# Layer 1 visits of a two-layer graph network: no clearings by POOL, and gathers that wait for more recent sums

**Profile.** The page is one execution under the profiler, slowest core; times in us unless marked ns, Lnnn a source line. Parts: engine busy times, 40 slices in busy tenths (PEclk is TensorE's granted clock), DMA queues, the critical chain, the costliest instruction groups (busy, mean ns, idle before and its releaser), DMA issues. The chain is left out here.

```text
span 3759.3 us, 48731 instructions
## 1 busy us (share of the span) xinstructions
PE 2757.1 (73%) x12850; PEld 2205.8 (59%) x12850; DVE 2491.6 (66%) x5847; ACT 1554.9 (41%) x5077; POOL 2304.0 (61%) x2271
## 2 busy tenths in 40 slices
PE   4577666777777546646888887888888753999983
PEld 4444444456666445535766666666666552999962
DVE  6468888789999886556766565665655567444438
ACT  6882000079999632134433333333333242333334
POOL 0477778777777504574777777777777620565520
PEclk8788787799999857868866666666666655999985
DMA  5333333334443343622444444444444734222234
GB/s 152 104 105 96 88 87 87 92 109 115 115 114 112 86 103 112 143 69 83 126 126 123 124 124 122 126 123 124 126 122 125 94 126 134 66 72 71 71 103 146
DMA packets 220768, 408.51 MB, mean 109 GB/s; under 512 B 51598, under 2 KB 134545, under 8 KB 220371
## 3 DMA queue, kind: packets, MB, share of 16 engines
q0 software_dynamic: 102192, 279.12, 28.3%
q1 hardware_dynamic: 118308, 126.27, 11.0%
HBM read 342.96 MB, written 62.28 MB: 108 GB/s over the span
## 5 line engine op out<-in xcount | busy, mean ns | idle before, releaser
L534 POOL DMA_INDIRECT arena<-h_table,arena x1712 | 1729.5, 1010 | 578.7 <-issue 463.5
L548 DVE TENSOR_TENSOR arena<-arena,ps 128x260 f32 (+1 forms) x1712 | 717.4, 419 | 346.9 <-PE ps L1216 138.3
L2201 PE MATMUL ps<-arena 128*128 128x260 f32 x1760 | 715.6, 571 | 211.0 <-DVE arena L548 207.1
L2201 PEld LDWEIGHTS ps<-arena 128*128 128x128 f32 x1760 | 476.5, 288 | 403.9 <-DVE arena L548 251.8
L1216 PE MATMUL ps<-arena 128*128 128x256 f32 x1664 | 509.8, 427 | 190.0 <-DVE arena L884 105.3
L1216 PEld LDWEIGHTS ps<-arena 128*128 128x128 f32 x1664 | 314.1, 209 | 312.8 <-DVE arena L884 193.7
L717 ACT ACTIVATE arena<-arena 128x112 f16<-128x112 f16 x1568 | 444.8, 377 | 17.7 <-DVE arena L983 17.7
L2068 ACT ACTIVATE ps<-arena 128x32 f32<-128x32 f32 x110 | 22.1, 201 | 809.1 <-DVE arena L2124 809.1
L2183 PEld LDWEIGHTS ps<-arena 128*128 128x128 f32 x1760 | 310.2, 265 | 15.1 <-issue 4.5
L2183 PE MATMUL ps<-arena 128*128 x1760 | 295.6, 305 | 4.3 <-issue 4.3
L884 DVE TENSOR_SCALAR arena<-arena 128x128 f32<-128x128 f32 x832 | 289.7, 349 | 0.4
(11 more groups left out here) (521 smaller groups left out, 4478.3 us busy)
## 6 DMA issues: line engine op xcount, KB each, us to landing
arena<-visit_lanes SPq DMA_DIRECT2D x110, 256.0 KB, 3.6
arena<-h_table,arena POOLq DMA_INDIRECT x1712
arena<-in_L_ffn_w SPq DMA_DIRECT2D x32, 512.0 KB, 7.2
xn_table<-arena SPq DMA_DIRECT2D x14, 896.0 KB, 4.1
slot_out<-arena SPq DMA_DIRECT2D x21, 512.0 KB, 3.8
arena<-y_rows SPq DMA_DIRECT2D x12, 896.0 KB, 9.5
h_table<-arena SPq DMA_DIRECT2D x7, 924.0 KB, 4.4
h_table<-arena SPq DMA_DIRECT2D x7, 896.0 KB, 4.2
```

What stands on the lines that cost most here:

```text
L534: pool.indirect_dma_start(slot[:, 0:width], None, table, bass.IndirectOffsetOnAxis(ap=idx, axis=0)).then_inc(done, 16)
L548: dve.tensor_tensor(to, to, bank(b, width), ALU.add).then_inc(gnn_add, 1)
L2201: pe.matmul(bank(sum_bank(g * U + u), ACC_W), hot[:, g % 3, u, :], rows[r][:, u, 0:ACC_W], start=True, stop=True).then_inc(gnn_ps, 1)
```

**Timings so far.**

| | before |
|---|---|
| median of 3 runs | 3751.77 us (3749.29 to 3756.17) |
| profiled execution, its own time | 3761.06 us |
| its span in the trace | 3759.3 us |
| busy PE / PEld | 73% / 59% |
| busy DVE / ACT / POOL | 66% / 41% / 61% |
| mean granted TensorE clock | 0.78 of full speed |
| layer 1 visits in the span | from about 1788 to 3015 us |

**Task.**

```
h = (xn @ W).reshape(n, 4, 64)
h_l, h_r = (a_l * h).sum(-1), (a_r * h).sum(-1)
e = leaky(h_l[row] + h_r[col], 0.2)
ex = exp(e - segment_max(e, row)[row])
msg = (ex / segment_sum(ex, row)[row])[:, :, None] * h[col]
out = segment_sum(msg, row)
```

**Modification.** POOL no longer clears `v_w`. The wait in front of every four gathers asks for more: at visit n it waits until n - 20 sums are done (`LEAD` = 24 visits, less `HALF_U`), where it asked for n - 28. It begins at n = 24, in the fourth group, where it began at n = 32. The wait on `mx_ps` for the first four groups stays.

```diff
+        LEAD = (R - 1) * U
...
                     if n % HALF_U == 0:
-                        if n >= R * U:
-                            pool.wait_ge(gnn_ps, n + (SUMS_BEFORE + HALF_U))
-                        elif n % U == 0 and r:
+                        if n >= LEAD:
+                            pool.wait_ge(gnn_ps, n - LEAD + (SUMS_BEFORE + R * U + HALF_U))
+                        if n < R * U and n % U == 0 and r:
                             pool.wait_ge(mx_ps, -(-r * SLOT_W // (B * D)))
                         pool.sem_inc(dma_turn, 1)
-                        if n and n % U == 0:
-                            G.then(pool.memset(v_w, 0.0))
                     gather_row(pool, rows[r][:, u, :], ROW1, v_idx[:, n:n + 1], h1_table, rows_done[r])
```

**Outcome.** Faster: a run takes 1.6% less time than it did.

| | before | after |
|---|---|---|
| median of 4 runs each | 3751.44 us (3749.29 to 3756.17) | 3691.53 us (3687.85 to 3694.45) |
| ratio to before | | 0.9838, 95% interval 0.9821 to 0.9855 |
| profiled execution, its own time | 3761.06 us | 3691.60 us |
| span | 3759.3 us | 3689.9 us |

The change makes the kernel 60 us faster; the forecast was 78.6. The time, 3691.5 us, is inside the range of 3664 to 3700, and 18 us above the 3673 predicted. It lies outside the 3664 to 3684 that the sum alone gave.

A forecast was written before the change was run, and what follows sets the result against it. POOL's chain of gathers was taken to bound the layer 1 visits. Clearings removed, 88.0 us, less 9.4 us of new wait at G3 gave 78.6 us off the median 3751.8: 3673 us, range 3664 to 3700.

The forecast's parts named there:

- the sum alone: Whole kernel: gain of 78.6 us off the median, 3673 us, widened to 3664 to 3684 for single gathers and the clock.
- Which engine sets the pace: Even stretch of layer 1: POOL's own chain of gathers sets the pace, 10.93 us a group; DVE, PE and ACT wait.
- 10.10: Layer 1 visits: the new pace in us a group, 10.93 - 0.83, with PE and DVE able to go well below.
- the 24% that PE needs at the higher level: PE in layer 1: needs 24% at the higher clock level for a pace of 10.10 us, and has 36%.
- A group's start then costs 1.25 us between gathers, not 2.08: 0.83 us a group: POOL at each group's start: removing the clearing saves 0.83 us, 88.0 us over 106 clearings.
- The 0.06 us a group: POOL's even stretch: difference between 10.87 us from steps and 10.93 measured, put down to slightly longer gathers here and there.
- gathers grow longer: POOL's layer 1 gathers: a shifted phase against DVE adds 1.8 us a group, 3863 us; chance 0.02.
- The new wait costs its start and nothing in the middle: POOL's wait on sums: 9.4 us before G3, shifting its start 6.9 us; nothing later, with some 13 us of slack.
- The end stays as it is: From G106 to the last score: slow transfers set the pace, and the 56.64 us stay unchanged.
- a granted clock of 0.68 or more: PE in layer 1: sign that the forecast is right, less idle time keeping or raising the mean clock of 0.68.
- the rivals in which PE sets the pace: Layer 1: PE held at 1.2 GHz, 3771 us, chance 0.03; or PE pacing some of the time, 3704 us, 0.08.
- PE setting the pace at times: Layer 1: PE sets 10.1 to 10.7 us a group some of the time; 3704 us at 10.4; chance 0.08.

The follow-up runs named there:

- the last experiment: The kernel before (clearings, 28 back) with the lane number of DVE's comparison read from PSUM, against the kernel before: 3751.7 us, ratio 0.9988.

**Why the prediction came out as it did.**

**Which engine sets the pace: right.** POOL does, before and after. DVE waits for every landing in both. With no gather held the pace is 10.02 us, at which DVE still waits 1.7 us a group (164.9 us, 96 times, from 1880 to 2840 us), so 10.10 was no limit of PE or DVE either. One comparison in the forecast was uneven: the 24% that PE needs at the higher level is a share of its work, and the 36% beside it a share of the time. As a share of the time it is 24% x 7.06 / 10.10, some 17%, so the margin was wider than stated.

**"A group's start then costs 1.25 us between gathers, not 2.08: 0.83 us a group": right for the gap, mis-sized as a gain per group.** The clearings took 86.5 us of gaps between G3 and G106 with them, 0.84 us a group, and cost 88 us by the last experiment. The pace fell by 0.685 us a group and not 0.83, since the fourth gather grew by 0.23 us in the mean, of which 0.08 came back in the others. This is the term that was off: the forecast took the gathers' length as given when their place against DVE moved. The 0.06 us a group that it put down to "gathers that take a little longer here and there" was the same thing at work: gathers above 0.95 us have 6.5 us of excess between G3 and G106, and they are mostly third ones that ran beside the comparison. With the same clearings and the lane number in PSUM that excess is 0.6 us.

**The rival "gathers grow longer": dismissed for a wrong reason.** It was priced as all eight gathers at layer 0's mean and given 0.02. It came true for one gather of eight, and the sign that was named for it came: a mean of 975 ns, above 957. The argument against it was that the phase between POOL and DVE changes in the visits anyway. It hardly does: DVE is released by POOL's landing, so the phase is nearly the same in group after group, and anything that is added to POOL between landing and gather, or taken away, moves it in all of them. The earlier trace rows show it for one group. The Trainium skill's rule on the shared port (SBUF — State Buffer, "Who interferes with whom") stood beside this rival, and "DVE's operations stay the same" was no answer to it, for what counts is when they run.

**The new wait costs its start and nothing in the middle: right.** 7.3 us against 6.9. POOL is idle for 10.55 us in front of G3; less the gap of 0.3 that is a wait of 10.25 us, where 9.4 and at most 10 were forecast, since POOL was ready 0.45 us earlier and the sums 0.4 us later. In the middle no wait is longer than 0.3 us.

**The end stays as it is: right,** 56.6 and 56.5 us.

**PE's clock: right.** 0.73 in the even stretch where it was 0.68: "a granted clock of 0.68 or more" was forecast. The reason given with it, less idle time, is not what the rows show. PE's busy share fell, from 877.3 of 1060 us to 793.0 of 980, while it did the same work per group in shorter groups. The Trainium skill's rule (TensorE: Matmul & The Clock Gate, "What's actually happening") is that sustained activity releases the slow clock; whether the denser work is what raised it here, no run separates. Neither of the rivals in which PE sets the pace came.

**The sum.** 88.0 - 9.4 = 78.6 us forecast; by the trace 86.5 us of gaps, less 15.9 of longer gathers and 7.3 at the start, and 0.2 gained at the end: 63.5 us; by the medians 59.9, with an interval of 54 to 67.

**The range: partly luck.** The time fell inside it because room had been left for another case, PE setting the pace at times, and that case did not come. The case that came had been priced at 3863 us.

**What to carry to other kernels.**

When one engine waits for another in each round, their phase is fixed, and an instruction that seems only to fill time can be what sets it: before taking it out, look at what each remaining instruction will then run beside. A POOL that issues indirect gathers one right behind the other was slowed here by a DVE `tensor_tensor` of two SBUF operands and by a `tensor_scalar` that began at the wrong moment; one operand in PSUM removed this at the price of a longer DVE operation (1.22 us, not 0.75). And a kernel whose time does not follow the size of such a filler in proportion (half of it: 12 us, the rest: 54 us) hints at a phase.

**What the runs showed of the hardware.**

- An indirect gather of 0.95 us on POOL and a DVE operation can hold each other, and the one that began first goes on. A `tensor_scalar` that began 0.10 us or more ahead of the gather: the gather ended 0.81 us after it. One that began from 0.09 us ahead to 0.46 us behind: no delay unless it ran past 0.83 us, then the gather ended 0.12 us after it. One that began 0.47 to 0.69 us behind: DVE's operation took up to 1.00 us in place of 0.75.
- The `tensor_scalar` (bf16 to f32, 1024 elements, 0.75 us) holds the gather in both ways. A `tensor_tensor` of two SBUF operands (1.22 us) was seen to hold it in the first way only. The same `tensor_tensor` with one operand in PSUM, 1.22 us too, holds it in neither, in 103 of 103 groups.
- A DVE memset of PSUM columns right ahead of the `tensor_scalar` made the harmless place harmful (1.48 and 1.58 us for the gather), a PSUM copy of the same columns did not (0.97 us). Which property of the memset does that wasn't tried.
- The scores of the last four groups come 12.7 to 14.1 us apart in every kernel here, with or without clearings, at a DMA share of 0.90 before, 0.89 after and 0.87 with the lane number from PSUM. Their cause was not looked into.
